# A routed-expert and attention kernel: another order for the attention stage's opening, tables worked out a step earlier, rewrites later, and products into an unused bank at the head of three stages

## The edit

In the attention stage, steps -3 to 0 are replaced by an order of their own (`opening`) on VectorE, ScalarE and TensorE, and step 1 is written out apart:

- Group 0's residual, moments, powers and normalization go by half groups (`h`); group 1's normalized rows and transposes stand inside group 0's attention, and the second norm's rows and transposes of group 0 inside group 1's attention. In step 1 those of group 1 stand inside group 2's attention, group 0's rewrites as well, and group 1's choice (`choose`) stands behind it, ahead of step 1's first gate.
- ScalarE computes one exponential of a constant at the stage's very start.
- The rewrite of the odd chunk moves from behind `phi_q` to behind `largest`, from step 2 on. In stage 1 both rewrites of a step move down, the odd one to the step's end; POOL sends the odd chunk's second choice between the next group's two first-choice chunks.
- `tables` moves from step 8 to step 7, behind `places`, and in the attention stage `table` and `tables_out` go along; in stage 1 these two stay in step 8, `tables_out` right behind the step's first gate.
- TensorE multiplies constants by a weight block into a bank that nothing reads: 64 products at the attention stage's head (into `p_b`, which attention overwrites), 12 at the head of each expert stage.

The core of the diff:

```diff
+def spin(pe, k, bank, count):
+    for _ in range(count):
+        pe.matmul(bank[:, 0:UP], k.onesr[:], k.w13h[:, 0:UP], start=True, stop=True)
...
 # POOL, n == 0
                     for g in range(GROUPS):
-                        first(g)
-                        second_choice(g)
+                        first(2 * g)
+                        if g >= 2:
+                            second_choice(2 * g - 1)
+                        first(2 * g + 1)
+                        second_choice(2 * g)
+                        if g in (0, GROUPS - 1):
+                            second_choice(2 * g + 1)
...
 # VectorE, stage 1, step(s)
                     gates(m)
                     if s == GROUPS:
-                        tables()
-                    rewrite(2 * (s - 1))
+                        tables_out()
                     gates(m + 1)
                     outs(2 * (s - 1) - 1)
-                    if s == GROUPS:
-                        tables_out()
+                    rewrite(2 * (s - 1))
                     gates(m + 2)
-                    rewrite(2 * (s - 1) + 1)
+                    if s == 1:
+                        rewrite(1)
...
+                    if s == GROUPS - 1:
+                        tables()
                     gates(m + 5)
+                    if s > 1:
+                        rewrite(2 * (s - 1) + 1)
...
 # VectorE, attention stage
+                def features(a):
+                    phi_q(a, 0)
+                    phi_q(a, 1)
+                    shifts(a - 1)
+                    shifts_a(a + 1)
+                    phi_k(a, 0)
+                    phi_k(a, 1)
+                def choose(s):
+                    largest(s)
+                    indices(s)
+                    hot(s)
+                def opening():
+                    for h in range(2):
+                        residual(h)
+                        moments_a(0, h)
+                        if h == 1:
+                            shifts_a(0, 0)
+                        variances_a(0, h)
+                    residual(2)
+                    shifts_a(0, 1)
+                    residual(3)
+                    moments_a(1)
+                    variances_a(1)
+                    phi_q(0, 0)
+                    phi_q(0, 1)
+                    shifts_a(1)
+                    phi_k(0, 0)
+                    phi_k(0, 1)
+                    residual(4)
+                    phi_k(0, 2)
+                    phi_k(0, 3)
+                    heads_only(0)
+                    residual(5)
+                    moments_a(2)
+                    attended(0, 0)
+                    attended(0, 1)
+                    moments(0)
+                    variances(0)
+                    variances_a(2)
+                    features(1)
...
+                    choose(0)
+                    moments_a(3)
+                    variances_a(3)
+                    sums(0)
+                    places(0)
+                    low(0)
+                    low(1)
                 def step_1(s):
+                    if s == 1:
+                        features(a)
+                        rewrite(0)
+                        phi_k(a, 2)
+                        phi_k(a, 3)
+                        heads_only(a)
+                        attended(a, 0)
+                        attended(a, 1)
+                        choose(s)
+                        rewrite(1)
...
 # ScalarE
+                def opening():
+                    act.activation(primed[:], k.minus1[:], ACT.Exp)
+                    for c in range(2):
+                        rows_a(c)
+                        turned_a(c)
+                    features(0, 2)
...
 # TensorE
+                def opening():
+                    spin(pe, k, p_b, 64)
+                    turn_a(0)
+                    turn_a(1)
+                    attention(0, turn_a, 2)
+                    attention(1, turn, 0)
+                    gating_mm(0)
+                    turn_a(4)
+                    turn_a(5)
+                    count(0)
...
-                        if i == 2 and s == GROUPS:
+                        if i == 4 and s == GROUPS - 1:
                             table()
...
 # TensorE, experts
+                spin(pe, k, p_y[1], 12)
                 load_experts(0, list(range(HEAD)))
```

More of the change, by code:

```diff
@@ L354, in scales, with first @@
                                        ).then_inc(rstd, 1)
-                def first(g):
-                    if not 0 <= g < GROUPS:
-                        return
+                def first(c):
+                    g = c // 2
                     pool.wait_ge(slots, g + 1)
@@ L697, in step @@
                             weight_low(2 * s + 1)
+                def features(a):
[38 more added lines that the diff above has]
+                    features(1)
+                    residual(6)
+                    phi_k(1, 2)
+                    phi_k(1, 3)
+                    heads_only(1)
+                    residual(7)
+                    attended(1, 0)
+                    attended(1, 1)
+                    moments(1)
+                    variances(1)
+                    choose(0)
[5 more added lines that the diff above has]
+                    low(1)
@@ L797, in _ @@
                 else:
-                    for s in range(-3, GROUPS + 2):
+                    opening()
+                    for s in range(1, GROUPS + 2):
                         step_1(s)
@@ L913, in projected, with features @@
                     act.activation(kvp[:], p_b[:, D:2 * D], ACT.Copy).then_inc(kvpr, 1)
+                def features(a, c):
+                    exp_q(a, 0)
+                    exp_q(a, 1)
+                    exp_k(a, 0)
+                    exp_k(a, 1)
+                    (rows_a if a == 0 else rows)(c)
+                    exp_k(a, 2)
+                    exp_k(a, 3)
+                    (rows_a if a == 0 else rows)(c + 1)
+                def opening():
[4 more added lines that the diff above has]
+                    features(0, 2)
+                    turned_a(2)
+                    projected(0)
+                    turned_a(3)
+                    features(1, 0)
+                    turned(0)
+                    projected(1)
+                    turned(1)
+                    rows_a(4)
+                    exps(0)
+                    rows_a(5)
+                    turned_a(4)
+                    high(0)
+                    turned_a(5)
+                    high(1)
                 def step_1(s):
                     a, f, m = s + 1, s + 1, 6 * (s - 1)
[L917 to L918 removed]
+                    turning, attending, gating = (g < GROUPS for g in (s + 2, a, s))
+                    if s == 1:
+                        features(a, 2)
+                        turned(2)
+                        projected(a)
+                        turned(3)
+                    elif attending:
                         exp_q(a, 0)
@@ L962, in _ @@
                 else:
-                    for s in range(-3, GROUPS + 1):
+                    opening()
+                    for s in range(1, GROUPS + 1):
                         step_1(s)
@@ L1157, in step_1 @@
                         downs(m - 2)
-                        if i == 0 and gating:
+                        if i == (1 if s == 1 else 0) and gating:
                             count(s)
```

172 lines of the change are left out of this document (98 added, 74 removed).

## The computation

```python
x = x + 0.5 * ffn(layernorm(x))          # x: 8 x 1024 tokens of 128 values
x = x + attention(layernorm(x))
x = x + 0.5 * ffn(layernorm(x))          # the same weights again

def attention(x):                        # 16 heads of 8, linear attention, no softmax
    q, k, v = elu(x @ Wq + bq) + 1, elu(x @ Wk + bk) + 1, x @ Wv + bv
    kv = einsum('bhnd,bhnf->bhdf', k, v)
    return einsum('bhnd,bhdf->bhnf', q, kv) @ Wp + bp

def ffn(x):                              # 16 experts, two for each token
    scores = softmax(x @ gate_w + gate_b)
    y = sum over the two best e of score_e * ((silu(x @ w1[e] + b1[e]) * (x @ w3[e] + b3[e])) @ w2[e] + b2[e])
    z = (silu(x @ sw1 + sb1) * (x @ sw3 + sb3)) @ sw2 + sb2     # the shared expert
    return y + z
```

## Baseline

| | us |
|---|---|
| median of 3 runs | 977.5 (976.7 to 983.77) |
| the profiled execution | 985.87 |
| its span, first to last instruction | 984.1 |
| busy in it: TensorE, VectorE, POOL, ScalarE | 805.0, 581.4, 560.2, 469.6 |

### Profiler output for the unedited kernel

One profiled execution on the slowest core, in us unless ns is written; L12 is line 12 of the kernel. 1 busy time (PEld: TensorE's weight loads), 2 busy tenths in 40 slices (PEclk: granted clock), 3 DMA queues, 4 the chain that ended last, 5 costly groups with the idle time before them and its releaser, 6 DMA issues. The chain is left out here.

```text
span 984.1 us, 20397 instructions
## 1 busy us (share of the span) xinstructions
PE 805.0 (82%) x5348; PEld 716.1 (73%) x5349; DVE 581.4 (59%) x2144; ACT 469.6 (48%) x967; POOL 560.2 (57%) x584
## 2 busy tenths in 40 slices
PE   2899989977999999816788998999874999999910
PEld 2677777767999999804566886787654999999910
DVE  7677775644555555544566776766542555555536
ACT  3355654423555555415455665674312555555500
POOL 1476666752777777721167465754540777776730
PEclk9998997997999999957789999999886999999965
DMA  9921221132333333251022201110112333333349
GB/s 277 145 66 60 71 64 52 45 86 72 101 104 103 104 102 95 83 169 34 25 87 79 71 31 39 36 37 31 41 52 68 99 102 101 106 102 99 94 169 373
DMA packets 83816, 90.45 MB, mean 92 GB/s; under 512 B 20391, under 2 KB 69421, under 8 KB 82733
## 3 DMA queue, kind: packets, MB, share of 16 engines
q1 hardware_dynamic: 64046, 45.41, 17.9%
q0 software_dynamic: 17408, 35.95, 10.9%
q10 hardware_dynamic: 2304, 8.39, 2.1%
HBM read 47.45 MB, written 44.37 MB: 93 GB/s over the span
## 5 line engine op out<-in xcount | busy, mean ns | idle before, releaser
L1252 POOL DMA_INDIRECT ys<-e_y,e_x x288 | 275.8, 958 | 150.8 <-issue 87.4
L346 POOL DMA_INDIRECT xs<-f_xrow,f_slot x256 | 254.1, 993 | 137.9 <-issue 71.7
L1371 PE MATMUL e_py<-w,e_at 97*128 (+1 forms) x1152 | 152.1, 274 | 0.0
L1371 PEld LDWEIGHTS e_py<-w,e_at 97*128 97x128 f32 (+1 forms) x1152 | 139.9, 191 | 0.1
L1276 DVE TENSOR_TENSOR e_a<-e_pu,e_sil 128x352 f32<-128x352 f32 x144 | 75.6, 525 | 97.8 <-ACT e_sil L1302 97.8
L1283 DVE TENSOR_SCALAR e_y<-e_py,e_x 128x128 f32<-128x128 f32 x288 | 87.9, 347 | 57.9 <-PE e_py L1371 57.6
L1034 PEld LDWEIGHTS f_pz<-sw,f_gated 128*128 128x128 f32 (+1 forms) x768 | 102.6, 196 | 16.0 <-DVE f_gated L543 6.4
L1302 ACT ACTIVATE e_sil<-e_pu 128x352 f32<-128x352 f32 x144 | 66.7, 463 | 90.9 <-PE e_pu L1348 90.9
L849 ACT ACTIVATE f_sil<-f_phg,sb 128x512 f32<-128x512 f32 (+1 forms) x96 | 65.3, 684 | 92.2 <-PE f_phg L1020 87.6
L1034 PE MATMUL f_pz<-sw,f_gated 128*128 128x128 f32 (+1 forms) x768 | 104.1, 280 | 4.0 <-DVE xa L553 4.0
L1346 PE MATMUL e_pu<-w13h,e_xth 128*128 x288 | 107.3, 373 | 0.0
(11 more groups left out here) (166 smaller groups left out, 1347.2 us busy)
## 6 DMA issues: line engine op xcount, KB each, us to landing
e_x<-xs SPq DMA_DIRECT2D x288, 65.0 KB
f_yt<-ys SPq DMA_DIRECT2D x16, 512.0 KB, 4.8
c_yt<-ys SPq DMA_DIRECT2D x8, 1024.0 KB, 10.4
ys<-e_y,e_x POOLq DMA_INDIRECT x288, 2.3
xa<-in_attn_x ACTq DMA_DIRECT2D x8, 512.0 KB, 10.4
xs<-f_xrow,f_slot POOLq DMA_INDIRECT x256, 2.4
out<-xa ACTq DMA_DIRECT2D x8, 512.0 KB
f_raw<-in_ffn_w SPq DMA_DIRECT2D x32, 88.0 KB
```

The lines of the kernel that those rows point to most:

```text
L346: pool.indirect_dma_start(xs, bass.IndirectOffsetOnAxis(slot[:, q, i:i + 1], 0), xrow[:, i, :], None).then_inc(done, 16)
L1252: pool.indirect_dma_start(ys, bass.IndirectOffsetOnAxis(xin[r][:, t, D:D + 1].bitcast(I32), 0), y[r][:, t, :], None).then_inc(sent[r], 16)
L1371: last = pe.matmul(p_y[r][:, t * D:(t + 1) * D], at[r][0:rows_, q], w2, start=c == 0, stop=c == 1, skip_group_check=True)
```

## A guess before measuring

The attention stage's middle was taken as bound by TensorE, its head by waits, its end by late copies; expert stages follow their first send. Terms 15 + 10 + 3 + 4 + 1 = 33 from 985.9, less 8.4 for the median: 944, range 931 to 960.

## Timing with the edit

Faster: a run takes 3.6% less time than it did.

The changed kernel takes **945.9 us** (median of 4 runs, 942.5 to 948.7), the kernel before 980.6 beside it: ratio 0.964, 95% interval 0.958 to 0.971. In a second comparison they were 946.0 and 982.4, ratio 0.963 (0.958 to 0.968). Predicted were 944 and a range of 931 to 960.

What follows compares the result with a forecast made beforehand.

Steps and rivals of the forecast that it cites:

- A: Attention stage's tail: earlier tables and copies 8.7 us, gates 4.8, earlier choice 1.5; sum 15 us gained, bounds 8.7 and 18.
- C: Attention steps 2 to 6: odd chunk's rewrite moved down no longer waits; 3 us gained, bounds 0 and 4.4.
- E: Stage 1: 3 us gained from rewrites, sends 2 later from four more; net 1 us gained, bounds 4 gained, 4 lost.
- B: Attention stage's opening: first gap between groups closes, second 9 us, first up product earlier; net 10 us gained, bounds 4 and 17.
- D: Heads of both expert stages: twelve products raise the clock early; 2 us each, 4 together, bounds 0 and 5.
- cases 1 to 4: Outcomes under 967.7 us: as summed 944 (0.55), opening's lead lost 951 (0.2), head products fail 954 (0.08), copies hinder sends 953 (0.1).
- remainder: Whole kernel: several shortfalls at once, 965 us, chance 0.04, about half of it counted as faster.
- The gates' 4.8: Attention stage's tail, step 8: tables no longer sit between two gates, so the compute shortens by net 4.8 us.
- Rival 2: Attention's opening gives its lead back, second gap stays at 11.2 us; its gain falls to 3, total 951; chance 0.2.
- rival 3: Stage heads: added products do not raise the clock, first projections 6 us later, expert heads gain 0; 954 us, chance 0.08.
- Rival 4: Attention stage's end: copies running beside the last sends hinder each other, 9.5 us come back; 953 us, chance 0.1.
- Rival 5: Attention stage's middle: TensorE at 1.2 GHz makes it slower; 1025 us if half the stretch did; chance 0.03.

Runs made afterwards that it cites:

- the last experiment: Changed kernel with three VectorE waits moved off work that does not need them, plus eleven short products in TensorE's short waits: 933.6 us, ratio 0.951.

## Afterwards

### Why the prediction was right, and where its steps were not

The time was right, and A was the largest part, as said. But C and E, put at 3 and 1, gave 7 to 10 and 8, while B and D gave less than their 10 and 4; that the sum fits is in part luck. Two errors lie under it: the profiled terms sum to 43 and 39 us, not 33, and the medians moved by only 35 to 36, as the profiled execution of before is longer than its usual run. Undone one at a time, A, B, C, D (with the products at the attention's head) and E cost 12.4, 11.9, 8.6, -0.4 and 5.0 us in the times, 37.5 together, each good to several us. (The prediction's cases 1 to 4 and half of its remainder add up to 0.95, not 0.94.) Point by point:

**A**, 15: measured 13.1 and 17.9; over nine profiles this end took 71.1 to 76.8 us with a mean of 74.9, a gain of 14. The copies' part holds (8.7 predicted, 8.2 measured). The gates' 4.8 is the doubtful part, 0 to 4.6. The choice of step 7 comes 2.3 and 4.0 us sooner, where 1.5 was put. The last rewrite did stay the thing that is late, with 5.20 us.

**B**, 10: measured 8.3 and 5.8. The first up product was put 73 us behind the start and came at 74.1 and 75.3. The terms inside differ, and that they add up is luck: group 0's attention took 12.7 us and not 16.5, as its clock was full; group 1's took 18.7, for VectorE's variances and a wait for POOL's powers stood in front of the features that TensorE waited for, and the clock was at 0.5 from 449.4 to 456.2 us; group 2's took 18.2; the second gap was 9.5, as allowed (9). Given back were 4.0 and 5.2, against 3.2. Rival 2 put B at 3, which neither profile shows.

**C**, 3, bounds 0 and 4.4: measured 10.0 and 6.9. This step failed in its size: it priced a wait of VectorE at its own length. No odd rewrite of steps 2 to 6 waits any more, as said. What the step left out is that TensorE's wait is followed by work at 1.2 GHz, which the prediction had counted at the heads and behind one wait in A, but not here; and the 3.1 us between the two profiles are low clock that comes and goes. The upper bound was wrong for the same reason.

**D**, 4: measured 3.6 and nothing. The premise, that the rise seen behind steady products can be had by issuing some, was half right: at the expert stages' heads rival 3's condition holds in some executions, at a price of about 2 us, not 10, since the real products come soon after. At the attention stage's head the clock rose during the 64 products in every profile that has them.

**E**, 1: measured 8.4. The end was read correctly: sends end last, and the four more cost 5.0 as worked out, of which 3.8 were spare, where 3 was put. The step that failed is the "3 of rewrites": the slots came 9.65 us earlier, because the rewrites' 5.5 us sat in front of weights for which TensorE waited, and the clock fell behind two of these waits. With the old order put back, 6.6 of the 9.65 us return.

**Rival 4** is out: beside the copies the sends are issued every 1.26 us as before, but for the first two (1.83 and 1.41), and the issue of the copies takes 11.12 us beside them, exactly as alone (11.59 in stage 1). With the tables late and no copies beside the sends, the last rewrite still waits 4.69 us, not 5.20. The Trainium skill, page "DMA: Bandwidth & Descriptors", section "Issuing engines are not separate DMA queues", says that both streams share 16 engines and interleave; no larger price of it shows here. **Rival 5** is out as well: the middle's clock rose to 0.99.

### What to carry to other kernels

Where TensorE runs near its bound, price each of its waits twice: the wait, and the products behind it at half the clock; in the four steps waits of TensorE of 1.4 to 2.4 us made their steps longer by 1.8 to 2.4 times their length. Before a wait is moved on an in-order engine, ask who stands behind it and needs nothing from it: the three moves of the last experiment gave 10.8 of its 12.4 us, while products in idle time alone made no difference in the times.

When a profile is longer than the median, look for stretches of low clock in it before subtracting terms from it, and take a second profile of the same kernel: single stages differed by up to 5 us between two executions of one program.

### What the runs showed of the hardware

The granted clock fell to 0.5 behind waits of TensorE as short as 1.42 us, in some executions in steps whose longest wait near it was 0.60 us, and stayed at 1.00 behind others of 2.45 us and, in stage 1 of the changed kernel's first profile, of 3.48 us. The clock's rise is as uneven: of two runs with 18 products at the head of the first expert stage, one reached a mean of 0.77 between 216 and 218 us, the other had 0.50 there and 0.53 between 218 and 220, though both began at 214.0 and neither paused before that.
